# One interleaved stream of FFN and recurrence tiles in a three-part layer on eight cores

**Profile.** The page is one execution under the profiler, slowest core; times in us unless marked ns, Lnnn a source line. Parts: engine busy times, 40 slices in busy tenths (PEclk is TensorE's granted clock), DMA queues, the critical chain, the costliest instruction groups (busy, mean ns, idle before and its releaser), DMA issues.

```text
span 4928.1 us, 68203 instructions; the slowest of 8 cores (4919.8 to 4928.1 us)
## 1 busy us (share of the span) xinstructions
PE 4464.6 (91%) x25223; PEld 2372.1 (48%) x25223; DVE 3053.8 (62%) x4014; ACT 2431.1 (49%) x2598; POOL 700.5 (14%) x1414
## 2 busy tenths in 40 slices
PE   3579999999999999978888885999999999999999
PEld 2434444444444444446666663444444444444444
DVE  5756655666655666647777775666655666655664
ACT  3444444444444444437777774444444444444443
POOL 0021111111111111100000001111111111111111
PEclk8789999999999999999999997999999999999999
DMA  7511111111111111112222221100001100001100
GB/s 240 171 56 35 35 35 41 38 35 35 35 35 41 37 35 35 35 52 73 85 87 87 86 78 61 43 35 35 35 35 37 41 35 35 35 35 41 38 35 26
DMA packets 69481, 261.43 MB, mean 53 GB/s; under 512 B 7048, under 2 KB 7200, under 8 KB 68896
## 3 DMA queue, kind: packets, MB, share of 16 engines
q1 hardware_dynamic: 69152, 257.07, 15.1%
HBM read 156.38 MB, written 100.66 MB: 52 GB/s over the span
## 4 chain that ended last, share of the span: by engine, by line
PE 83%; ACT 7%; DVE 2%; issue 1%; DMA 1%; ACTq 0%; DVEq 0%; POOL 0%; SPq 0%; POOLq 0%
PE f_po L543 36%; PE f_pm L460 32%; PE g_pg L729 10%; ACT f_q2T L441 4%; PE f_pt L435 3%; DVE g_xnT L714 1%; ACT g_xnB L697 1%; PE g_to L807 1%; PE g_ti L705 1%; ACT f_sqj L490 1%; DVE g_xg L813 0%; DMA f_b2c<-L_ffn_b 0%; ACT g_ar L736 0%; ACT g_bi L740 0%; ACT g_ar L750 0%
## 5 line engine op out<-in xcount | busy, mean ns | idle before, releaser
L543 PE MATMUL f_po<-w2T,f_q2T 128*128 128x512 fp8e4 x8192 | 1808.8, 379 | 79.8 <-ACT f_q2T L441 79.8
L460 PE MATMUL f_pm<-w1T,f_q1T 128*128 128x512 fp8e4 x8192 | 1835.4, 380 | 9.7 <-ACT f_q1T L441 9.7
L543 PEld LDWEIGHTS f_po<-w2T,f_q2T 128*128 128x128 f16 x8192 | 787.3, 98 | 1045.6 <-issue 137.7
L460 PEld LDWEIGHTS f_pm<-w1T,f_q1T 128*128 128x128 f16 x8192 | 792.1, 98 | 920.5 <-issue 17.5
L478 ACT ACTIVATE f_h<-f_h 128x1024 f32<-128x1024 f32 x512 | 541.5, 1058 | 1042.2 <-DVE f_h L473 1042.2
L473 DVE SCALAR_TENSOR_TENSOR f_h<-f_pm,f_col,f_b1c 128x1024 f32<-128x1024 f32 x512 | 655.4, 1280 | 449.5 <-PE f_pm L460 442.1
L483 DVE TENSOR_REDUCE f_col<-f_h 128x1 f32<-128x1024 f32 x512 | 623.1, 1217 | 203.2 <-ACT f_h L478 189.9
L555 DVE SCALAR_TENSOR_TENSOR f_xb<-f_po,f_col,f_xb 128x1024 f32<-128x1024 f32 x128 | 164.4, 1284 | 772.0 <-PE f_po L543 740.2
L441 ACT CAST f_q1T<-f_pt 128x1024 f16<-128x1024 int8 x128 | 129.5, 1012 | 908.2 <-PE f_pt L435 908.2
L490 ACT ACTIVATE f_sqj<-f_h 128x2048 bf16<-128x2048 f32 x256 | 487.4, 1904 | 0.4
L441 ACT CAST f_q2T<-f_pt 128x2048 f16<-128x2048 int8 x256 | 472.7, 1847 | 19.4 <-PE f_pt L435 19.4
(11 more groups left out here) (87 smaller groups left out, 2992.8 us busy)
## 6 DMA issues: line engine op xcount, KB each, us to landing
p_ring<-L_ffn_w SPq DMA_DIRECT2D x80, 512.0 KB, 6.3
f_xb<-L_attn_x SPq DMA_DIRECT2D x64, 512.0 KB, 4.1
xs<-f_xb SPq DMA_DIRECT2D x64, 512.0 KB, 2.9
g_xg<-xs SPq DMA_DIRECT2D x32, 1024.0 KB, 5.1
xs<-g_xg SPq DMA_DIRECT2D x32, 1024.0 KB, 4.3
f_xb<-xs SPq DMA_DIRECT2D x64, 512.0 KB, 3.8
y<-f_xb SPq DMA_DIRECT2D x64, 512.0 KB, 2.9
p_ring<-L_attn_Wa SPq DMA_DIRECT2D x8, 512.0 KB, 4.8
```

The lines of the kernel that those rows point to most:

```text
L460: a = put("tensor", lambda t, k=k, hf=hf, o=o: t.matmul(pm[i][:, hf * 512:(hf + 1) * 512], q1T[j % 2][:, k * 128:(k + 1) * 128], w1T[:, o: ...
L543: a = put("tensor", lambda t, fc=fc, n=n: t.matmul(po[:, n * 512:(n + 1) * 512], q2T[:, fc * 128:(fc + 1) * 128], w2T[:, fc * D + n * 512: ...
```

**Old kernel.**

| | before |
|---|---|
| time, median of 3 | 4929.82 us (4928.97 to 4930.2) |
| the profiled execution: its own time | 4929.64 us |
| its span (slowest core) | 4928.1 us; all cores 4919.8 to 4928.1 us |
| PE busy | 4464.6 us (91%) |
| DVE busy | 3053.8 us (62%) |
| ACT busy | 2431.1 us (49%) |
| POOL busy | 700.5 us (14%) |
| granted TensorE clock, mean by core | 0.965 to 0.968 |

**Task.**

```python
def bitlinear(x, w, b):                       # w ternary, activations int8
    xq = act_quant(rmsnorm(x))                # round(x * 127 / max|x|) per token
    return einsum('bsd,fd->bsf', xq, weight_quant(w)) + b

def ffn(x):                                   # D = 1024, F = 4096
    h = gelu(bitlinear(x, w1, b1), approximate=False)
    return bitlinear(h, w2, b2)

def recurrence(x):                            # along the 4096 positions
    rt = sigmoid(x @ Wa.T + ba); it = sigmoid(x @ Wx.T + bx)
    a = exp(-8 * softplus(-Lam) * rt)
    b = sqrt(1 - a * a) * (it * x)
    # h[t] = a[t] * h[t-1] + b[t]; returns all h

x = x + 0.5 * ffn(layernorm(x))
x = x + recurrence(layernorm(x))
x = x + 0.5 * ffn(layernorm(x))               # same weights as the first pass
```

**Modification.**

- The three phases become one. A plan gives each slot one FFN tile of either pass: tiles 0 to 9 of the first pass, then in general two tiles of the first pass to one of the second until the first is used up, then the rest of the second pass: 128 slots in all.
- A recurrence tile is spread over three slots, from slot 5 on: transposes in (stage 0), gates and half the scan (stage 1), the other half and the transposes out (stage 2). `recur(j, at)` puts its pieces between the four parts of the second product.
- The transposed gate weights no longer stay in SBUF. The weight phase stores them to DRAM (wg), and each recurrence tile reads them in 8 pieces of 512 KB into two buffers.
- All transposes and the gates share two PSUM banks (aux); before, the recurrence had seven banks of its own in its phase.
- x tiles have 4 buffers (5 before), q2 one (two before), the recurrence's input 2 (4 before), and its other tiles one each (two before).
- The recurrence works by halves of the features: conversion to bf16, decay, root, product and scan.

The FFN helpers that are left out are as before, with n, the tile's place in the stream, for j.

```diff
+                g = n % 4
+                st["wev%d" % b] = put("scalar", lambda s: s.copy(
+                    stage[g][:], pw[b][:]), waits=[t_m, st.get("stage%d" % g)])
+                st["stage%d" % g] = dma("sWA" if g % 2 == 0 else "sWB", dst,
+                                        stage[g][:],
+                                        [st["wev%d" % b],
+                                         st.get("stage%d" % ((g + 2) % 4))])
...
+def plan():
+    n_tiles = NTOK // 128
+    n1 = n3 = 0
+    slots = []
+    while n3 < n_tiles:
+        i = len(slots)
+        due = n1 < n_tiles and 1 + 3 * (n1 // 2) - (n1 % 2 == 0) <= i
+        if not due and n3 < n_tiles and i >= 5 + 3 * (n3 // 2) + 5 and n3 < n1:
+            slots.append((3, n3))
+            n3 += 1
+        elif n1 < n_tiles:
+            slots.append((1, n1))
+            n1 += 1
+        else:
+            slots.append(None)
+    return slots
+def stream_phase():
+    NX = 4
...
+        xg = [psb(f"g_xg{i}", [128, 2 * D]) for i in range(2)]
+        xn = psb("g_xn", [128, D])
+        xnT = psb("g_xnT", [128, 8 * TW])
+        xnB = psb("g_xnB", [128, 8 * TW], BF16)
+        ar = psb("g_ar", [128, 8 * TW])
+        bi = psb("g_bi", [128, 8 * TW])
+        sq = psb("g_sq", [128, 8 * TW])
+        gw = [psb(f"g_w{i}", [128, 2 * D], BF16) for i in range(2)]
+        gbn = psb("g_bnb", [128, 24])
+        gcol = [psb(f"g_col{i}", [128, 8]) for i in range(2)]
+        pm = [ph.enter_context(nc.psum_tensor(f"f_pm{i}", [128, 1024], F32))
+              for i in range(2)]
+        po = ph.enter_context(nc.psum_tensor("f_po", [128, 1024], F32))
+        aux = [ph.enter_context(nc.psum_tensor(f"aux{i}", [128, 512], F32))
+               for i in range(2)]
...
+            def load(n):
+                kind, m = tiles[n]
+                waits = [before(n, NX).get("stored"), before(n, 2).get("load")]
+                if kind == 3:
+                    waits.append(G[m // 2]["stored"])
+                b, r = gtile(m)
+                T[n]["load"] = dma("sLA" if n % 2 == 0 else "sLB", xb[n % NX][:],
+                                   (x_in if kind == 1 else xs2)[b, r:r + 128, :], waits)
...
+            def transp(src, blocks, dst, waits_pe, waits_act):
+                i = next_aux()
+                words = src.bitcast(BF16)
+                out = aux[i][:].bitcast(BF16)
+                for c in range(blocks):
+                    a = put("tensor", lambda t, c=c: t.transpose(
+                        out[:, c * 128:(c + 1) * 128],
+                        words[:, c * 128:(c + 1) * 128], ident_b[:]),
+                        waits=(waits_pe + aux_free[i]) if c == 0 else [])
+                pair = out[:, 0:blocks * 128].bitcast(I8).rearrange(
+                    "p (c t i) -> p c i t", t=128, i=2)
+                ev = put("scalar", lambda s: s.copy(
+                    dst.rearrange("p (c i t) -> p c i t", i=2, t=128), pair),
+                    waits=[a] + waits_act)
+                aux_free[i] = [ev]
+                return a, ev
...
+            def g_weights(c):
+                i = c % 2
+                wg_load[i] = dma("sWA" if i == 0 else "sWB", gw[i][:], wg[c],
+                                 [wg_free[i], wg_load[i]] + tok_wg)
...
+            def g_tr_in(t, m, h):
+                i = next_aux()
+                for c in range(4):
+                    k = h * 4 + c
+                    a = put("tensor", lambda q, c=c, k=k: q.transpose(
+                        aux[i][:, c * 128:(c + 1) * 128],
+                        xn[:, k * 128:(k + 1) * 128], ident_f[:]),
+                        waits=[G[t]["xn%d" % m]] + aux_free[i] if c == 0 else [])
+                G[t]["tin%d" % m] = a
+                src = aux[i][:].rearrange("p (k w) -> p k w", k=4)
+                ks, ws = slice(h * 4, h * 4 + 4), slice(m * 128, (m + 1) * 128)
+                e1 = put("vector", lambda v: v.tensor_copy(xnT_r[:, ks, ws], src),
+                         waits=[a, g_before(t).get("tout%d" % h),
+                                g_before(t).get("carry%d" % h)])
+                e2 = put("scalar", lambda s: s.copy(xnB_r[:, ks, ws],
+                                                       xnT_r[:, ks, ws]),
+                         waits=[e1, g_before(t).get("gates")])
+                G[t]["xnT%d" % h] = e1
+                G[t]["xnB"] = e2
+                aux_free[i] = [e1]
+            def g_gate(t, c):
+                i = next_aux()
+                w = gw[c % 2]
+                for h in range(2):
+                    for k in range(8):
+                        a = put("tensor", lambda q, h=h, k=k: q.matmul(
+                            aux[i][:, h * TW:(h + 1) * TW],
+                            w[:, h * D + k * 128:h * D + (k + 1) * 128],
+                            xnB[:, k * TW:(k + 1) * TW],
+                            start=(k == 0), stop=(k == 7)),
+                            waits=[G[t]["xnB"], wg_load[c % 2]] + aux_free[i]
+                            if h + k == 0 else [])
+                G[t]["gates"] = a
+                wg_free[c % 2] = a
+                sl = slice(c * TW, (c + 1) * TW)
+                put("scalar", lambda s: s.activation(
+                    ar[:, sl], aux[i][:, 0:TW], AF.Tanh, scale=0.5,
+                    bias=ba_h[:, c:c + 1]),
+                    waits=[a, g_before(t).get("scan%d" % (c // 4))])
+                e = put("scalar", lambda s: s.activation(
+                    bi[:, sl], aux[i][:, TW:2 * TW], AF.Tanh, scale=0.5,
+                    bias=bx_h[:, c:c + 1]))
+                G[t]["bi%d" % (c // 4)] = e
+                aux_free[i] = [e]
+                if t + 1 < NG or c < 6:
+                    g_weights((c + 2) % 8)
...
+            def g_scan(t, h):
+                tj = G[t]
+                b = put("vector", lambda v: v.tensor_mul(
+                    bi[:, half(h)], bi[:, half(h)], sq[:, half(h)]),
+                    waits=[tj["p%d" % h], tj["s%d" % h]])
+                tj["b%d" % h] = b
+                for c in range(4 * h, 4 * h + 4):
...
+            def recur(j, at):
+                if j < 2:
+                    return
+                t, stage = (j - 5) // 3, (j - 5) % 3
+                live = 0 <= t < NG
+                if stage == 0:
+                    if live and at == 0:
+                        g_tr_in(t, 0, 0)
+                    if live and at == 1:
+                        g_tr_in(t, 0, 1)
+                        g_norm(t, 1)
+                    if live and at == 2:
+                        g_tr_in(t, 1, 0)
+                    if live and at == 3:
+                        g_tr_in(t, 1, 1)
+                    if at == 3 and t + 1 < NG:
+                        g_load(t + 1)
+                elif stage == 1:
+                    if live and at == 2:
+                        g_gated(t, 0)
+                        g_decay(t, 0)
+                    if live and at >= 0:
+                        g_gate(t, 2 * at)
+                        g_gate(t, 2 * at + 1)
+                    if at in (0, 1) and t + 1 < NG:
+                        g_stats(t + 1, at)
+                    if at == 2 and t + 1 < NG:
+                        g_norm(t + 1, 0)
+                    if live and at == 3:
+                        g_scan(t, 0)
+                elif live:
+                    if at == -1:
+                        g_decay(t, 1)
+                        g_gated(t, 1)
+                    if at == 1:
+                        g_scan(t, 1)
+                    if at == 2:
+                        g_tr_out(t, 0, 0)
+                        g_tr_out(t, 1, 0)
+                    if at == 3:
+                        g_tr_out(t, 0, 1)
+                        g_tr_out(t, 1, 1)
+                        g_store(t)
...
+            for j in range(len(slots) + 1):
+                cur, nxt, pre = tile(j), tile(j + 1), tile(j - 1)
+                ahead(j + 2)
+                if cur is not None:
+                    mm1(cur, 0)
+                    evict1(cur, 0)
+                if nxt is not None:
+                    stats(nxt)
+                if cur is not None:
+                    mm1(cur, 1)
+                    evict1(cur, 1)
+                if nxt is not None:
+                    quant1(nxt)
+                if cur is not None:
+                    square(cur, 0)
+                if pre is not None:
+                    t2(pre, 0)
+                if cur is not None:
+                    gmax(cur, 0)
+                    mm1(cur, 2)
+                    evict1(cur, 2)
+                    gmax(cur, 1)
+                if pre is not None:
+                    t2(pre, 1)
+                if cur is not None:
+                    mm1(cur, 3)
+                    evict1(cur, 3)
+                    gmax(cur, 2)
+                    gmax(cur, 3)
+                    scale2(cur)
+                recur(j, -1)
+                if pre is not None:
+                    mm2(pre, 0)
```

(202 more changed lines are left out.)

474 lines of the change are left out of this document (91 added, 383 removed).

**Estimate beforehand.** TensorE was taken to bound the kernel where the change acts. Gains of 230 us on recurrence tiles and 40 us at seams, less 55 us of order stalls, gave 4930 - 215 = 4715 us, range 4650 to 4805 us.

**Outcome.** Run time went down by 1.5%.

| | before | after |
|---|---|---|
| time of the runs that compare | 4928.97 to 4930.37 us | 4853.38 and 4855.96 us |
| ratio, after to before | | 0.9848, 95% interval 0.9824 to 0.9871 |
| span of the slowest core | 4928.1 us | 4854.4 us |
| PE busy | 4464.6 us (91%) | 4397.3 us (91%) |
| ACT busy | 2431.1 us (49%) | 2630.8 us (54%) |

The kernel became 1.5% faster, about 75 us, where 215 us were forecast; its time lies above the stated range of 4650 to 4805 us. A change of under 2% counts as "same" in the chances, to which 0.02 was given. Some executions of either kernel run at a lower clock on one die or both, and are left out of every comparison here.

The account below looks back on a forecast made before the run.

Parts of the forecast that it names:

- what is added: Costs in the merged stream: weight pieces, shared banks and table loads; only order stalls were counted, 55 us.
- The recurrence tile at 17.5 us instead of 24.7 us: Recurrence tiles spread between FFN products cost only TensorE's necessary work, saving 7.2 us on each of 32 tiles, 230 us.
- The seams at 40 us: TensorE's idle time at 2150 to 2200 us (23 us) and 2960 to 3000 us (17 us) goes, saving 40 us.
- Order stalls at 55 us: In the stream, a late weight piece or bank stops TensorE an estimated 0.6 us in each of 96 slots.
- The way to the other side: Shared banks and late weight pieces stop TensorE 3 us in each of 96 slots, 290 us, clock falls: 4950 us; slower 0.04.

**Why the prediction was wrong: a chain in the weight phase left out, and twice the stalls.**

**Main cause, measured.** The kernel gained 75 us (ratio 0.9848) where 215 us were forecast, because the new stores of the gate weights string their 16 loads one after the other. SyncE issues in program order; a store waits there for ScalarE's copy, and the next load stands behind it. Each piece then takes 7.8 us on average, and the first FFN matmul comes at 378.2 us instead of 276.3 us. With all loads queued ahead of the stores and nothing else changed the kernel took 4762 us, 93 us less. With only the stores added to the kernel before it took 5033 us, 103 us more. With the stores issued from ScalarE's queue it took 4767 us in one run and 4805 us in another. The Trainium skill has the ground of it in "DMA: Bandwidth & Descriptors", section "Anatomy of one DMA — SWDGE (gpsimd) path", in a sentence on DMA engines in general: a semaphore wait of a DMA is done by the issuing sequencer before dispatch, not by the DMA engines. By that rule, and with a queue in program order, a waiting store stops every later DMA of its engine. The trace agrees for SyncE: it waited 16 times for ScalarE's copy, 159.4 us in all, and each load is issued 0.5 us after the store ahead of it.

**The step that failed: "what is added".** The sum counted the gain in the recurrence and at its seams, and under "what is added" only stalls in the stream; the weight phase stood in it at nothing, and no reason was given. The diff showed the new store inside the loop that fetches, with its wait on the copy, but the prediction does not name the stores. The missing term is 102 us by the start of the first product, or 93 us by the time of the kernel with the loads queued first (4762 us). The rest of the 140 us that were missed, some 39 us, lies behind that start: the time from there to the end fell by 176 us, where 215 us were forecast.

**The recurrence tile at 17.5 us instead of 24.7 us: the right mechanism, a smaller gain.** The prediction let a tile cost only TensorE's own work of 17.5 us once FFN products fill its waits, and 1.8 us of stalls beside it, 19.3 us. The waits for the bf16 input (96.9 us) and the slow stretches are gone: from 378 us on the clock is 1.00. Measured in the stream, a tile costs 21.3 us (three slots of 109.8 us with it, 88.5 us without): 17.5 us, 3.3 us of waits (107 us over 32 tiles) and 0.5 us that no wait explains. Before it was 24.6 us (the 24.7 us of the sum was no quotient of the rows it named, 500 us by 20, but is near this). So the tiles gained 3.3 us each, 106 us in all, where 175 us were forecast after stalls. TensorE's own work was sized rightly: 32 gate matmuls go by in 3.5 us, and the slot that only adds the transposes in takes 31.2 us instead of 29.5 us.

**The seams at 40 us: too small, and that helped the number.** The prediction took TensorE's idle time at the two changes of phase, 23 and 17 us. A third piece was overlooked, the start of the second FFN pass. In this row of the kernel before (stretch, its length, then busy time of PE, PEld, DVE, ACT and POOL, clock, DMA share, GB/s) TensorE works 0.79 us of 28:

```profile
3001.00:3029.00 28.00, 0.79 (x5) 0.48 (x6) 3.79 (x7) 3.44 (x3) 6.40 (x6) 0.50 0.58 202
```

The idle time adds 27 us and makes 67 us. With the 106 us of the tiles it is 173 us, and 176 us were measured behind the start of the first product. That the stream came within 39 us of the forecast owes 27 us to this error, which offsets half of the stalls that were missed.

**Order stalls at 55 us: half of what came.** The prediction allowed 0.6 us in each of 96 slots for a bank or a weight piece that comes late. The three new waits for the shared banks make 107 us. The weight pieces cost TensorE nothing there, though they add 134 MB of reads (256 of 512 KB): a piece lands in 4.2 us. The table loads were also counted too high: six a recurrence tile (108 for 18 tiles from 1000 to 3000 us), not seven, as no load stands between gelu and tanh, whichever of the two comes first. How much of the 107 us could be had is only partly known: taking away the largest of these waits, 54 us, by another order on ScalarE gained 7 us (one run, 4754.70 us against 4762 us). The root then came later, VectorE's scan with it, and the next slot's work on the first product started 1 us later, so that the wait for the transposed activations of the second product rose from 73 to 111 us. The other two waits were not tried.

**The way to the other side**, to 4950 us, was stalls of 3 us in each slot with a lower clock after them. Neither came: 107 us over 96 slots is 1.1 us a slot, and the clock stayed at 1.00.

**What to carry to other kernels.**

When a change adds a DMA that waits for a computation, look at what stands behind it in the queue of the engine that issues it: loads that could run ahead belong in front of it or on another queue. Cost the phases that a change touches in passing with the same care as the one it is about; here 300 us of prologue took back more than half of what 4500 us gave. And a wait for a shared bank that vanishes by reordering its reader is a gain only if nothing else waits for the work that was put back: look for the next waiter, on every engine, before counting it. Last, measure what a moved piece costs where it now stands, in slots with it and without it; a sum of busy times alone hides the waits.

**What the runs showed of the hardware.**

- A load of 512 KB lands in 3.8 us (median) in the weight phase of the changed kernel, where only the 256 KB store of the piece before was issued beside it, and in 4.8 us among others in the kernel before. One after the other with their users they cost 7.8 us each; where the loads ran ahead, in the kernel before, the 16 casts that follow them took 14 us in all.
- A table load took 1283 ns here. "ScalarE: Activation LUTs" of the Trainium skill, section "What ACT_TABLE_LOAD costs", gives the same 1283 ns and adds a drain, 2.66 us in all. In the changed kernel the gap from the end of a square to the root behind the load is 1.37 us (2015.99 to 2017.36 us); the rest of that figure is not seen here.
- A weight stream of 4 MB per recurrence tile, which raised the traffic from 53 to 82 GB/s over the span, left TensorE without a single recorded wait for it. With ScalarE's decay moved behind the third gate pair there were 11 such waits, 8.0 us.
